# A three-layer CIN recommender tower on eight cores: pair rows in DRAM scratch, one 120-partition load per operand of a unit

## The diff under test

The scratch gets another layout. Per unit it now holds 138 "turn" rows (field r mod 39 in row r, 384 numbers wide for three tiles) and behind them 120 rows in blocks (three times the 39 fields and a padding row). So 120 partitions in a row of a chunk of `xb` are 120 consecutive rows of the scratch, and those of `xa` are the 120 block rows. Each of both is then read by one DMA over 120 partitions; before, `xb` took three DMAs over 40 partitions and `xa` one over 120 (as 3 x 40). What is stored grows with it: 60 rows of 512 bytes per tile in two DMAs before; 138 rows in two DMAs, and for units 2 to 5 another 120 rows in a third, now. `rows` has 120 partitions in place of 117, and the three new ones are set to zero by VectorE at the start, for which the gathers of units 1 to 5 wait. The number of stored bytes of a full unit goes from 92 to 396 KB; the loaded bytes stay as they are.

```diff
-X0_ROWS = FP + SPC * CH - 1
+TURNS = SPC * (CH - 1) + KC
+X0_ROWS = TURNS + KC
...
 def loads_of(u):
 
-    return 16 * (SPC + 1) * (u // 2) + (16 * SPC if u % 2 else 0)
+    return 32 * (u // 2) + (16 if u % 2 else 0)
+
+
+def stores_of(u):
+
+    return (2 if u == 1 else 3) * len(tiles_of(u))
...
-    x0_dram = nc.dram_tensor("x0_rows", (UNITS, X0_ROWS, SPC, P), F32).ap()
+    x0_dram = nc.dram_tensor("x0_rows", (UNITS, X0_ROWS, SPC * P), F32).ap()
...
-        rows = sb("rows", [KG, (UNITS - 1) * TB, D])
+        rows = sb("rows", [KC, (UNITS - 1) * TB, D])
...
                 k = len(tiles_of(u))
                 sp.wait_ge(gathered[u], 16 * TB)
+                row, turns = SPC * P, u * X0_ROWS * SPC * P
+                blocks = turns + TURNS * row
                 for s in range(k):
-                    own = rows[F * s:F * s + F, TB * (u - 1):TB * u, :].rearrange("f q d -> f (q d)")
-                    sp.dma_start(x0_dram[u, 0:F, s, :], own).then_inc(x0_stored, 16)
-                    sp.dma_start(x0_dram[u, F:X0_ROWS, s, :], own[0:X0_ROWS - F, :]).then_inc(x0_stored, 16)
-                sp.wait_ge(x0_stored, 2 * 16 * sum(len(tiles_of(v)) for v in range(1, u + 1)))
+                    own = rows[F * s:F * s + FP, TB * (u - 1):TB * u, :].rearrange("f q d -> f (q d)")
+                    dst = bass.AP(tensor=x0_dram.tensor, offset=turns + P * s, ap=[[row, F], [F * row, KC // F], [1, P]])
+                    sp.dma_start(dst, view(own[0:F, :], [[0, KC // F], [1, P]])).then_inc(x0_stored, 16)
+                    sp.dma_start(x0_dram[u, KC // F * F:TURNS, P * s:P * s + P], own[0:TURNS - KC // F * F, :]).then_inc(x0_stored, 16)
+                    if u >= 2:
+                        dst = bass.AP(tensor=x0_dram.tensor, offset=blocks + P * s, ap=[[row, FP], [FP * row, SPC], [1, P]])
+                        sp.dma_start(dst, view(own, [[0, SPC], [1, P]])).then_inc(x0_stored, 16)
+                sp.wait_ge(x0_stored, 16 * sum(stores_of(v) for v in range(1, u + 1)))
                 if u == 2:
                     sp.wait_ge(w1lo_ready, len(W1_CHUNKS))
                 if u >= 2:
                     sp.wait_ge(x1_full, u - 1)
-                row, start = SPC * P, u * X0_ROWS * SPC * P
-                for s in range(SPC):
-                    lo = PARTS[u][0][0]
-                    src = bass.AP(tensor=x0_dram.tensor, offset=start + (SPC * lo + s) * row,
-                                  ap=[[row, FP], [SPC * row, CH - lo], [1, P * k]])
-                    sp.dma_start(xb[u][FP * s:FP * s + FP, lo:CH, 0:P * k], src).then_inc(loaded[u % 2], 16)
+                lo = PARTS[u][0][0]
+                src = bass.AP(tensor=x0_dram.tensor, offset=turns + SPC * lo * row,
+                              ap=[[row, KC], [SPC * row, CH - lo], [1, P * k]])
+                sp.dma_start(xb[u][:, lo:CH, 0:P * k], src).then_inc(loaded[u % 2], 16)
                 if u >= 2:
-                    src = bass.AP(tensor=x0_dram.tensor, offset=start, ap=[[0, SPC], [row, FP], [1, P * k]])
+                    src = bass.AP(tensor=x0_dram.tensor, offset=blocks, ap=[[row, KC], [1, P * k]])
                     sp.dma_start(xa[:, u % 2, 0:P * k], src).then_inc(loaded[u % 2], 16)
...
+            pool.wait_ge(rows_cleared, 1)
             for q in range(TB):
                 gather(1, q)
...
+            dve.memset(rows[96:KC, :, :], 0.0).then_inc(rows_cleared, 1)
             dve.wait_ge(w0_in, 32)
```

More of the change, by code:

```diff
@@ L315, in program @@
         ones_ready = sem("ones_ready")
+        rows_cleared = sem("rows_cleared")
         rows_at_ready = sem("rows_at_ready")
@@ L422, in gather @@
                 pool.indirect_dma_start(
-                    out=rows[:, g, :], out_offset=None, in_=a["tables"],
+                    out=rows[0:KG, g, :], out_offset=None, in_=a["tables"],
                     in_offset=bass.IndirectOffsetOnAxis(ap=rows_at[:, PACKED + g:PACKED + g + 1], axis=0),
@@ L495, in turn_rows @@
                 pe.wait_ge(z1_summed, u)
-                pe.transpose(XT, rows[:, TB * (u - 1):TB * u, :].rearrange("k q d -> k (q d)"),
+                pe.transpose(XT, rows[0:KG, TB * (u - 1):TB * u, :].rearrange("k q d -> k (q d)"),
                              ident[0:KG, 0:KG]).then_inc(turned, 1)
```

## What the kernel has to compute

```python
# e: embeddings of 39 fields, 16 wide, gathered by ids from 39 tables: (B, 39, 16); everything is fp32
def cin_layer(X0, Xi, W, b):                     # X0 (B,39,16), Xi (B,Fi,16), W (128, 39*Fi)
    Wr = W.reshape(128, 39, Fi)
    return einsum('hjk,bjd,bkd->bhd', Wr, X0, Xi) + b[None, :, None]
x1 = cin_layer(e, e, W0, b0)                     # Fi = 39
x2 = cin_layer(e, x1, W1, b1)                    # Fi = 128
x3 = cin_layer(e, x2, W2, b2)                    # Fi = 128
z = concatenate([x1.sum(2), x2.sum(2), x3.sum(2)], 1)
h = concatenate([z, dense_ctx], 1)               # (B, 400)
y = relu(relu(h @ W_top1 + b_top1) @ W_top2 + b_top2) @ W_top3
```

## The kernel as it stood

| what | value |
|---|---|
| time, median of 3 runs | 217.67 us (216.71 to 218.12) |
| profiled execution: span of the slowest core, core 7 | 213.6 us |
| spans of the eight cores | 203.4 to 213.6 us |
| PE, DVE, ACT, POOL busy on core 7 | 84%, 73%, 62%, 62% of the span |
| packets of the hardware queue q1 | 7876, 14.53 MB, 25.9% of 16 engines' span |
| VectorE idle before L789, put down to DMA `xa<-x_rows` | 9.2 us in 2 waits, the longest 7.9 |
| TensorE's granted clock | 1.00 at most times, 0.50 in two stretches, near 25 us and from about 64 to 72 us |

### Profiler output for the unedited kernel

One profiled execution on the slowest core, in us unless ns is written; L12 is line 12 of the kernel. 1 busy time (PEld: TensorE's weight loads), 2 busy tenths in 40 slices (PEclk: granted clock), 3 DMA queues, 4 the chain that ended last, 5 costly groups with the idle time before them and its releaser, 6 DMA issues. The chain is left out here.

```text
span 213.6 us, 2976 instructions; the slowest of 8 cores (203.4 to 213.6 us)
## 1 busy us (share of the span) xinstructions
PE 179.6 (84%) x863; PEld 141.7 (66%) x863; DVE 156.5 (73%) x328; ACT 133.4 (62%) x455; POOL 133.4 (62%) x121
## 2 busy tenths in 40 slices
PE   4485059799907999997998987799999999998996
PEld 4385048467604797784776755587778887776994
DVE  0234045979229999999999899999999997898001
ACT  2050068549306679992997963969959899993002
POOL 4878704926816727699984888955986758762000
PEclk9999659999995599999999999999999999999999
DMA  6685230029996126200016300055000000000000
GB/s 126 175 271 135 63 98 3 20 62 216 178 299 236 38 55 178 62 3 4 6 31 189 79 4 6 19 129 132 15 2 3 0 0 2 3 0 0 0 3 0
DMA packets 9829, 15.20 MB, mean 71 GB/s; under 512 B 2365, under 2 KB 8534, under 8 KB 9686
## 3 DMA queue, kind: packets, MB, share of 16 engines
q1 hardware_dynamic: 7876, 14.53, 25.9%
q0 software_dynamic: 1376, 0.33, 1.7%
q10 hardware_dynamic: 562, 0.15, 0.5%
HBM read 14.55 MB, written 0.46 MB: 70 GB/s over the span
## 5 line engine op out<-in xcount | busy, mean ns | idle before, releaser
L453 POOL TENSOR_TENSOR prod<-prod 128x512 f32<-128x512 f32 x55 | 76.6, 1393 | 47.8 <-ACT prod L702 44.1
L702 ACT ACTIVATE prod<-Y,xe 128x128 f32<-128x128 f32 x368 | 100.6, 385 | 9.2 <-PE Y L580 8.7
L576 PE MATMUL Y<-w1hi,x1hi 128*128 128x512 f32 (+1 forms) x160 | 70.5, 441 | 20.1 <-DVE prod L818 9.9
L577 PE MATMUL Y<-w1lo,x1hi 128*128 128x512 f32 (+1 forms) x160 | 63.7, 398 | 0.0
L580 PE MATMUL Y<-w1hi,x1lo 128*128 128x512 f32 (+1 forms) x160 | 63.7, 398 | 0.0
L818 DVE SCALAR_TENSOR_TENSOR prod<-Y,xe,prod 128x128 f32<-128x128 f32 x224 | 61.6, 343 | 0.0
L576 PEld LDWEIGHTS Y<-w1hi,x1hi 128*128 128x128 f32 x160 | 30.9, 193 | 32.7 <-DVE prod L818 14.4
L422 POOL DMA_INDIRECT rows<-in_tables,rows_at x40 | 43.2, 1080 | 9.2 <-issue 9.2
L836 DVE TENSOR_REDUCE x<-prod 128x128 f32<-128x1664 f32 (+2 forms) x16 | 43.1, 2694 | 0.8 <-issue 0.4
L580 PEld LDWEIGHTS Y<-w1hi,x1lo 128*128 128x128 f32 x160 | 31.1, 194 | 7.1 <-DVE x1lo L801 0.4
L577 PEld LDWEIGHTS Y<-w1lo,x1hi 128*128 128x128 f32 x160 | 31.2, 195 | 5.9 <-issue 0.3
(11 more groups left out here) (74 smaller groups left out, 181.9 us busy)
## 6 DMA issues: line engine op xcount, KB each, us to landing
w1raw<-x_rows SPq DMA_DIRECT2D x6, 420.0 KB
xb<-x_rows SPq DMA_DIRECT2D x6, 420.0 KB
w<-in_w SPq DMA_DIRECT2D x1, 2496.0 KB
w1raw<-in_w SPq DMA_DIRECT2D x4, 512.0 KB
wt<-in_wt SPq DMA_DIRECT2D x1, 768.0 KB
xb<-x_rows SPq DMA_DIRECT2D x3, 240.0 KB
xa<-x_rows SPq DMA_DIRECT2D x4, 180.0 KB
rows<-in_tables,rows_at POOLq DMA_INDIRECT x40
```

The costliest lines, as they stand in the source:

```text
L453: pool.tensor_tensor(prod[:, t % 2, lo:lo + JB, :], prod[:, t % 2, lo:lo + JB, :], prod[:, t % 2, hi:hi + JB, :], ALU.add).then_inc(pool_s ...
L576: pe.matmul(y, xhi, w1hi[:, lo:hi], start=True, stop=False)
L577: pe.matmul(y, xhi, w1lo[:, lo:hi], start=False, stop=False)
L702: ins = act.activation(prod[:, t % 2, S_FIELDS.index(j), :], bank_of(FILLS * t + i)[:, H * n:H * n + H], ACT.Copy, scale=xe[:, u % XBUFS, ...
```

## On the chip

New time over old: 0.9699, so faster.

| | before | after |
|---|---|---|
| time, median of 7 runs each | 216.84 us | 211.99 us |
| ratio after/before | | 0.9699 (95% interval 0.9629 to 0.977): 3.0% faster |
| span of core 7 in the profiled execution | 213.6 us | 208.0 us |
| span of the slowest core | 213.6 us (core 7) | 209.8 us (core 5) |
| packets of queue q1; MB | 7876; 14.53 | 10579; 15.87 |

The ratio leaves out executions in which one die was slower at a lower clock; the medians hold them, and so differ by less, and the profiled execution after the change is one of them, with cores 4 to 7 the slower ones.

The account below looks back on a forecast made before the run. The wait for unit 2's loads was taken to bound the kernel. A load gain of 5.8 us less about 3.3 us for stores gave 217.7 - 2.5 = 215.2 us; predicted 215.4 us, range 210.5 to 219.5.

Parts of the forecast that it names:

- Where the time goes: Unit 2: the way from gathered rows to VectorE's first multiply bounds the kernel; VectorE idle 7.87 us, TensorE 6.54 us.
- The gain on the load: Unit 2's load: fullest engine holds 98 KB in place of 141 KB; 19.3 x 0.7 = 13.5 us, gain 5.8 us.
- The weights behind the load: Unit 2: weights issued behind the loads share the 16 DMA engines, explaining part of the 19.3 us; no size given.
- The loss on the stores: Unit 2: nine stores take 5.4 us in place of 3.6, plus 1.5 us for larger transfers: loss about 3.3 us.
- Clearing the three partitions of `rows`: Clearing of rows lies beside longer waits; no size given.
- Units 3 to 5: At units 4 and 5 quicker load and dearer stores about cancel; beyond units 2 and 4 loads are off the path.
- The clock: TensorE's clock, 0.50 after the idle time at unit 2, will probably still fall; no time given.
- The other side: Stores land 6 us later, load no quicker under the weights; units 2 and 4 wait longer: about 221 us.

## Looking back

### Why the prediction was right in direction and too small in size

**The measured outcome.** The kernel got 3.0% faster (0.9629 to 0.977 by the interval) because the loads of a unit (`xb`, the shifted copies of X0, and `xa`, X0 three times over) are now spread evenly over 15 of the 16 DMA engines (each load raises its semaphore 15 times as it lands). On core 7 the time from the first load's issue to the first multiply of unit 2, the second group of three tiles, fell from 19.3 to 10.7 us, and with it VectorE's wait there from 7.87 to 0.81 us. Two runs show that it is the spread: with only the `xb` load cut back into three pieces of 40 partitions the changed kernel took 215.3 us, not to be told from the kernel before (ratio 1.0008, 0.9949 to 1.0067), and 14.2 us from load to multiply (part of the load's gain is left there; why the time shows none of it stays open); cut into three pieces of 120 partitions, with the same number of transfers, it took 209.2 us, and 9.1 us from load to multiply.

**Where the time goes: right.** The prediction placed the cost at unit 2, where VectorE and behind it TensorE stood idle until the loads had landed. There the gain came: the multiply starts 6.65 us sooner, and 5.6 us of that are left at the end of the core.

**The gain on the load: the step that failed.** It was put at 5.8 us (19.3 to 13.5) and measured 8.6 (19.3 to 10.7). The prediction saw that 40-partition transfers used 10 or 11 of 16 engines, from a DMA share of 0.66, and took the fullest engine's part down by a third, 141 to 98 KB. It overlooked the read of `xa`, whose source begins with three copies of 40 rows. After the plateau at 0.67 the old load had a tail at 0.21, about three engines: they held 40 packets of `xa` beside 84 of `xb`, 124 packets or 190 KB. The fullest engine's part thus fell by almost half, to 64 packets or 98 KB, as did the time: 19.3 x 64/124 is 10.0 us, near the 10.7 measured. With only `xa` put back to three copies the tail came back (share 0.16), the load took 13.6 us and the kernel 214.2 us (median of 4, no interval). With only `xa` cut into 40-partition pieces, and everything else as before, the load took 14.6 us. The kernel then took 211.9 us, a ratio of 0.9836 (0.9651 to 1.0021). The stretches with the tail could have been read in the trace of before.

**The weights behind the load: right, but only as a remark.** The prediction let the weights that the same queue issues next explain part of the 19.3 us. With the weights issued behind unit 3's load instead, the old load took 12.6 us. With the old spread, 78 of the 128 packets of the largest weight began before the load was through, and load packets took 136 ns on average; without weights 95 ns. After the change 19 began, and packets took 113 ns. That idle engines take on the next transfer of the queue is how I read these counts; the runs show the counts and the times. Counted from the first packet to the end of the last, the old load took 15.9 us at unit 2 with the weights behind it and 11.7 at unit 3 without them; the even load takes 7.5 and 7.4 us. So the even spread shortened the load by 4.3 us where no weights were, and also did away with what the weights had cost. Moving the weights alone gained nothing clear of noise (ratio 0.9963, 0.9879 to 1.0048), although in the profiled execution unit 2's multiply started at 55.7 us, as after the change: unit 3's load, now ahead of the weights, took 15.4 us in place of 11.7, and waits of 0.68 and 1.80 us came up at units 3 and 5. The changed kernel has neither.

**The loss on the stores: too large, a second miss.** It was put at 3.3 us and measured 1.8: nine stores took 5.4 us to the first load's issue where six had taken 3.6, as the 0.6 us each gave, but the 1.5 us added for larger transfers never showed. Both misses have one sign, so nothing hid them: the multiply moved by 6.65 us and not by 2.5. Clearing the three partitions of `rows` cost at most 0.1 us there, as forecast: unit 2's first store was issued at 39.72 us, 39.62 before.

**Units 3 to 5: two misses that nearly cancel, by luck.** At units 4 and 5 the quicker load and the dearer stores were to cancel. At unit 4 they didn't: its wait of 1.32 us went. After the change unit 3's multiply is 5.0 us ahead, unit 4's 6.2, unit 5's 5.95. So 1.6 us were given back between units 2 and 3, which the prediction had no term for. From unit 2's multiply to unit 3's VectorE was busy all but 0.4 us before and without a break after, and some of its operations got longer: the subtractions that split off the operand's low part took 2.7 us before (lines with L794) and 4.6 us after (L806).

```profile
L794 DVE TENSOR_TENSOR xl<-w1raw,xh 120x768 fp32r<-120x768 f32 x2 | 2.1, 1072 | 0.0
L794 DVE TENSOR_TENSOR xl<-w1raw,xh 120x384 fp32r<-120x384 f32 x1 | 0.6, 556 | 0.0
...
L806 DVE TENSOR_TENSOR xl<-w1raw,xh 120x768 fp32r<-120x768 f32 x2 | 3.0, 1494 | 0.0
L806 DVE TENSOR_TENSOR xl<-w1raw,xh 120x384 fp32r<-120x384 f32 x1 | 1.6, 1639 | 0.0
```

GpSimd was busy 17.5 us in that stretch before and 23.0 after; whether that is what lengthened them wasn't tried.

**The clock: right.** TensorE's clock was to fall to 0.50 again after the idle time at unit 2. It does, for 3.4 us in place of 10.2 (from 64.5 and from 63.5 us), and once more for 3.4 us from 95.2 us on, where before it was at 1.00. What that gives in time can't be read apart; between units 2 and 3 there was little for it to give, as VectorE was busy for 29.3 of the 29.7 us there before the change.

**The other side: not seen.** The slow case was stores landing 6 us late and a load no quicker under the weights, for about 221 us. Neither half of it occurred: the stores took 1.8 us longer, and the load was 8.6 us quicker.

### What to carry to other kernels

Judge a DMA by its fullest engine, and add up the transfers of one operand set: look at the DMA share while they run alone. A plateau below 1.0 or a tail of a few tenths was unused width here, and each outermost dimension, of source and destination, should be asked for it, a broadcast of three copies above all. The section "Rules for kernel authors" of "DMA: Bandwidth & Descriptors" in the Trainium skill warns that a leading zero-stride broadcast of c copies confines a DMA to at most c engines; the tail at 0.21 agrees.

Look at what follows a narrow load in the queue: here the same load took 12.6 us from issue to multiply without the weights and 19.3 with them. The even load took 7.5 us from its first packet to the end of its last with the weights behind it (unit 2) and 7.4 without (unit 3). And before a layout is changed for it, try the small cure: cutting the broadcast read into three cut the old load to 14.6 us with no more bytes stored, though its gain in time (ratio 0.9836, 0.9651 to 1.0021) isn't clear of noise.

### What was unexpected of the hardware

- All engines busy didn't raise the rate by as much as the share. Unit 3's load, with no weights beside it, ran at 0.61 to 0.67 with 161 to 209 GB/s before, and at 0.95 to 1.02 with 182 to 204 GB/s after; a packet took 95 ns on average before and 118 after. Most of this load's gain lay in the even end: from its first packet to the end of its last it took 11.7 us before, 9.1 with only the tail of `xa` gone, and 7.4 after the change.
- The same load cut along the chunks ran faster. With three transfers in place of one for `xb`, the same bytes and the same 120 partitions, unit 3's load ran at 228 to 259 GB/s and took 6.4 us in place of 7.4, as this run's stretches of core 7 show:

```profile
74.00:76.00 2.00, 2.00 (x11) 1.70 (x10) 2.00 (x2) 1.47 (x5) 0.25 (x1) 1.00 0.98 259
76.00:78.00 2.00, 2.00 (x12) 1.36 (x11) 2.00 (x8) 1.68 (x7) 1.86 (x2) 1.00 1.01 232
78.00:80.00 2.00, 1.85 (x9) 1.24 (x8) 2.00 (x9) 2.00 (x9) 1.83 (x3) 1.00 0.94 228
```

  The cause wasn't tried; it is one profiled execution, and its time of 209.2 us has no interval.
- Storing 396 KB in place of 92 cost hardly more than the issue of three more DMAs: 1.8 us for 3 x 0.41 to 0.44 us of issue and a slightly later landing.
